# Layer 3's cross-attention: the values' product dealt in passes over four units, and the fifth piece of the probabilities handled first

### What is the reference?

```python
def _L3_xattn_ref(x, context, Wq, Wk, Wv, Wout, bout):
    HEADS, DIM_HEAD, ATTN_MATRIX_SCALE = 8, 128, 1.5
    SCALE = DIM_HEAD ** (-0.5)
    ...
    sim = jnp.einsum('hid,hjd->hij', qh, kh) * SCALE
    mean = jnp.mean(sim, axis=-1, keepdims=True)
    sim = (sim - mean) * ATTN_MATRIX_SCALE + mean
    attn = jax.nn.softmax(sim, axis=-1)
    out = jnp.einsum('hij,hjd->hid', attn, vh)
    ...
    return jnp.einsum('bni,iq->bnq', out, Wout) + bout
```

### What was edited?

Three things. The 15 passes of a group are dealt to the units of the next group as 4, 4, 4, 3 in place of 3, 3, 3, 6 (for the last head of a block as 5, 5, 5, 0 in place of 6, 6, 3, 0). The fifth piece is turned, rounded and subtracted ahead of the other four. And the semaphore `low_done` is split: `spill_done` tells that the fifth piece is subtracted (and `ps_b` free), `low_done` that the four pieces are; the turning of unit n now waits for `spill_done` of unit n-1 and for `low_done` of unit n-2, where it waited for all of unit n-1.

```diff
--- before.py
+++ after.py
@@ -1493,12 +1493,14 @@
         ps_a = ctx.enter_context(nc.psum_tensor(f"{p}_ps_a", [PART, 2, BLOCK], FP32))
         ps_b = ctx.enter_context(nc.psum_tensor(f"{p}_ps_b", [PART, BLOCK], FP32))
         ps_o = ctx.enter_context(nc.psum_tensor(f"{p}_ps_o", [PART, BLOCK], FP32))
-        names = ("x_cast", "x_ready", "s_ready", "less_ready", "prob_ready", "share_ready", "scaled_ready", "t_ready", "high_done", "low_done",
+        names = ("x_cast", "x_ready", "s_ready", "less_ready", "prob_ready", "share_ready", "scaled_ready", "t_ready", "high_done", "spill_done", "low_done",
                  "pv_done", "out_kept", "out_turned", "x_added")
-        (x_cast, x_ready, s_ready, less_ready, prob_ready, share_ready, scaled_ready, t_ready, high_done, low_done,
+        (x_cast, x_ready, s_ready, less_ready, prob_ready, share_ready, scaled_ready, t_ready, high_done, spill_done, low_done,
          pv_done, out_kept, out_turned, x_added) = (sem(n) for n in names)
         tokens = lambda j: slice(j * PART, (j + 1) * PART)
 
+        PASSES = [(c, v, p) for c in range(UCHUNKS) for v, p in ((0, 0), (0, 1), (1, 0))]
+
         def place(n):
 
             g, j = divmod(n, J)
@@ -1506,7 +1508,8 @@
 
         def pieces(u, j):
 
-            return (((0, 1), (2, 3), (4,), ()) if u == U - 1 else ((0,), (1,), (2,), (3, 4)))[j]
+            count = 5 if u == U - 1 else 4
+            return PASSES[count * j:count * (j + 1)]
 
         def former(n):
 
@@ -1536,7 +1539,9 @@
                 def turned(n):
                     pe.wait_ge(scaled_ready, n + 1)
                     if n:
-                        pe.wait_ge(low_done, n)
+                        pe.wait_ge(spill_done, n)
+                    if n >= 2:
+                        pe.wait_ge(low_done, n - 1)
                     late = n - FREE
                     if 4 <= late <= 7:
                         o.turn_tile(pe, late - 4, ps_b)
@@ -1544,26 +1549,24 @@
                         o.turn_logits(pe, ps_b)
                     if COLUMNS <= late <= COLUMNS + 1:
                         o.turn_columns(pe, late - COLUMNS, ps_b)
-                    for c in range(UCHUNKS):
+                    for c in (4, 0, 1, 2, 3):
                         rows = PART if c < 4 else ULAST
                         out = ps_a[:, n % 2, c * PART:(c + 1) * PART] if c < 4 else ps_b[0:ULAST, 0:PART]
                         mm = pe.transpose(out, scaled[:, n % 2, c * PART:c * PART + rows], m.ident[:])
                         if c >= 3:
                             mm.then_inc(t_ready, 1)
 
-                def weighted(b, u, chunks):
+                def weighted(b, u, passes):
                     at_u, g = u * UCHUNKS, b * U + u
-                    if u == 0 and chunks[:1] == (0,) and b:
+                    if u == 0 and b and passes[0] == PASSES[0]:
                         pe.wait_ge(x_added, b)
+                    pe.wait_ge(spill_done, J * (g + 1))
                     pe.wait_ge(low_done, J * (g + 1))
-                    for c in chunks:
+                    for c, v, q in passes:
                         rows = PART if c < 4 else ULAST
-                        (v_high, v_low), (p_high, p_low) = ((t[0:rows, at_u + c, :] for t in values),
-                                                            (t[0:rows, g % 2, c, :] for t in (prob_high, prob_low)))
-                        pe.matmul(ps_o[:], v_high, p_high, start=(u == 0 and c == 0), stop=False)
-                        pe.matmul(ps_o[:], v_high, p_low, start=False, stop=False)
-                        mm = pe.matmul(ps_o[:], v_low, p_high, start=False, stop=(u == U - 1 and c == UCHUNKS - 1))
-                    if u == U - 1 and UCHUNKS - 1 in chunks:
+                        mm = pe.matmul(ps_o[:], values[v][0:rows, at_u + c, :], (prob_high, prob_low)[q][0:rows, g % 2, c, :],
+                                       start=(u == 0 and (c, v, q) == PASSES[0]), stop=(u == U - 1 and (c, v, q) == PASSES[-1]))
+                    if u == U - 1 and passes[-1] == PASSES[-1]:
                         mm.then_inc(pv_done, 1)
 
                 def turn_out(b):
@@ -1584,7 +1587,7 @@
                             weighted(b, u, pieces(u, n % J))
                         if u == U - 1 and n % J == J - 1:
                             turn_out(b)
-                weighted(BLOCKS - 1, U - 1, tuple(range(UCHUNKS)))
+                weighted(BLOCKS - 1, U - 1, PASSES)
                 turn_out(BLOCKS - 1)
 
             @block.scalar
@@ -1607,10 +1610,10 @@
                     b, u, j = place(n)
                     half = (b * U + u) % 2
                     act.wait_ge(t_ready, 2 * n + 1)
+                    nc.scalar.activation(prob_high[0:ULAST, half, 4, tokens(j)], ps_b[0:ULAST, 0:PART], ACT.Copy).then_inc(high_done, 1)
+                    act.wait_ge(t_ready, 2 * n + 2)
                     nc.scalar.activation(prob_high[:, half, 0:4, tokens(j)], ps_a[:, n % 2, :].rearrange("p (c t) -> p c t", c=4),
                                          ACT.Copy).then_inc(high_done, 1)
-                    act.wait_ge(t_ready, 2 * n + 2)
-                    nc.scalar.activation(prob_high[0:ULAST, half, 4, tokens(j)], ps_b[0:ULAST, 0:PART], ACT.Copy).then_inc(high_done, 1)
 
                 def keep_out(b):
                     act.wait_ge(pv_done, b + 1)
@@ -1665,9 +1668,6 @@
                     b, u, j = place(n)
                     half, late = (b * U + u) % 2, n - FREE
                     dve.wait_ge(high_done, 2 * n + 1)
-                    dve.tensor_tensor(prob_low[:, half, 0:4, tokens(j)], ps_a[:, n % 2, :].rearrange("p (c t) -> p c t", c=4),
-                                      prob_high[:, half, 0:4, tokens(j)], ALU.subtract)
-                    dve.wait_ge(high_done, 2 * n + 2)
                     if 4 <= late <= 7:
                         o.keep_tile(dve, late - 4, ps_b)
                     if late == 9:
@@ -1675,7 +1675,10 @@
                     if COLUMNS <= late <= COLUMNS + 1:
                         o.keep_columns(dve, late - COLUMNS, ps_b)
                     dve.tensor_tensor(prob_low[0:ULAST, half, 4, tokens(j)], ps_b[0:ULAST, 0:PART],
-                                      prob_high[0:ULAST, half, 4, tokens(j)], ALU.subtract).then_inc(low_done, 1)
+                                      prob_high[0:ULAST, half, 4, tokens(j)], ALU.subtract).then_inc(spill_done, 1)
+                    dve.wait_ge(high_done, 2 * n + 2)
+                    dve.tensor_tensor(prob_low[:, half, 0:4, tokens(j)], ps_a[:, n % 2, :].rearrange("p (c t) -> p c t", c=4),
+                                      prob_high[:, half, 0:4, tokens(j)], ALU.subtract).then_inc(low_done, 1)
 
                 def add_out(b):
                     dve.wait_ge(out_turned, b + 1)
```

### What does the profiler show before the change?

The page is one execution under the profiler, slowest core; times in us unless marked ns, Lnnn a source line. Parts: engine busy times, 40 slices in busy tenths (PEclk is TensorE's granted clock), DMA queues, the critical chain, the costliest instruction groups (busy, mean ns, idle before and its releaser), DMA issues. The chain is left out here.

```text
span 1841.1 us, 26262 instructions
## 1 busy us (share of the span) xinstructions
PE 1655.7 (90%) x8535; PEld 1225.3 (67%) x8535; DVE 1205.4 (65%) x3351; ACT 933.5 (51%) x2281; POOL 485.7 (26%) x456
## 2 busy tenths in 40 slices
PE   5388895898899998999989999998999999989998
PEld 2266663677566665998966666665888888756554
DVE  6978757668356645378757677666777777655553
ACT  3855654555444444565643424224666666555443
POOL 4776651210100000144432000001554554410000
PEclk8598997899999999999999999999999999999999
DMA  3000000000878891000245646540000100021111
GB/s 112 1 13 1 1 1 17 31 1 1 195 149 153 152 160 44 6 1 4 47 142 133 150 82 141 111 116 11 13 1 1 24 1 1 1 92 41 40 41 41
DMA packets 58289, 104.81 MB, mean 57 GB/s; under 512 B 9375, under 2 KB 13447, under 8 KB 58152
## 3 DMA queue, kind: packets, MB, share of 16 engines
q1 hardware_dynamic: 57048, 101.89, 24.7%
q10 hardware_dynamic: 1104, 1.24, 0.3%
HBM read 100.68 MB, written 2.42 MB: 56 GB/s over the span
## 5 line engine op out<-in xcount | busy, mean ns | idle before, releaser
L775 PE MATMUL L_ffn_ps_acc<-L_ffn_hidden,L_ffn_down 128*128 128x512 f32 x640 | 325.9, 593 | 1.4 <-DVE L_ffn_hidden L905 1.0
L1721 POOL TENSOR_TENSOR room<-room,L_xattn_share 128x616 f32<-128x616 f32 x128 | 155.6, 1216 | 160.0 <-DVE L_xattn_share L1662 145.9
L838 ACT ACTIVATE L_ffn_middle<-L_ffn_ps_h 128x512 f32<-128x512 f32 x132 | 77.8, 598 | 165.3 <-PE L_ffn_ps_h L267 160.0
L265 PE MATMUL L_ffn_ps_h<-L_ffn_x_high,L_ffn_up_high 128*128 128x512 f32 x224 | 152.5, 681 | 6.6 <-POOL L_ffn_up_low L703 6.6
L265 PE MATMUL L_ffn_ps_h<-L_ffn_x_high_odd,L_ffn_up_high 128*128 128x512 f32 x224 | 152.3, 680 | 0.0
L896 DVE TENSOR_TENSOR L_ffn_gated<-L_ffn_middle,L_ffn_ps_h 128x512 f32<-128x512 f32 x132 | 90.5, 686 | 93.9 <-PE L_ffn_ps_h L267 53.5
L912 DVE TENSOR_TENSOR L_ffn_hidden<-L_ffn_middle,L_ffn_share 128x512 f32<-128x512 f32 x128 | 88.7, 709 | 94.9 <-ACT L_ffn_middle L845 79.6
L775 PEld LDWEIGHTS L_ffn_ps_acc<-L_ffn_hidden,L_ffn_down 128*128 128x128 f32 x640 | 118.2, 189 | 32.8 <-issue 5.8
L1610 ACT ACTIVATE L_xattn_prob_high<-L_xattn_ps_a 128x512 fp32r<-128x512 f32 x128 | 76.7, 599 | 116.6 <-PE L_xattn_ps_a L1550 116.6
L833 ACT ACTIVATE L_ffn_hidden<-L_ffn_middle 128x512 f32<-128x512 f32 x136 | 84.3, 631 | 94.3 <-PE L_ffn_ps_acc L775 48.5
L265 PE MATMUL L_xattn_ps_s<-L_xattn_keys_T_high,L_xattn_x_high 128*128 128x308 f32 x384 | 123.7, 322 | 7.0 <-DVE L_xattn_x_low L1648 3.3
(11 more groups left out here) (585 smaller groups left out, 4200.6 us busy)
## 6 DMA issues: line engine op xcount, KB each, us to landing
L_ffn_share<-L_ffn_shares SPq DMA_DIRECT2D x64, 512.0 KB, 11.2
L_ffn_share_rest<-L_ffn_shares SPq DMA_DIRECT2D x64, 512.0 KB, 15.5
L_ffn_share<-L_ffn_shares SPq DMA_DIRECT2D x32, 256.0 KB, 3.4
room<-L_ffn_ups SPq DMA_DIRECT2D x15, 512.0 KB, 5.8
L_ffn_down<-L_ffn_downs SPq DMA_DIRECT2D x6, 512.0 KB, 10.4
L_ffn_down<-L_ffn_downs SPq DMA_DIRECT2D x8, 256.0 KB, 5.2
l_cos<-dft_cos SPq DMA_DIRECT2D x1, 1024.0 KB, 5.6
l_sin<-dft_sin SPq DMA_DIRECT2D x1, 1024.0 KB, 7.6
```

The lines of the kernel that those rows point to most:

```text
L265: pe.matmul(out, w_high, x_high, start=True, stop=False)
L775: pe.matmul(ps_acc[:], down(c), hidden[:, n % HIDDEN, :], start=(c == 0), stop=(c == N - 1 and kind != "gelu")).then_inc(hid_used, 1)
L1721: pool.tensor_tensor(scaled[:, n % 2, :], prob[:, n % 2, :], share[:, n % 4, :].to_broadcast([PART, UNIT]), ALU.mult).then_inc(scaled_read ...
```

### What were the times without the change?

| what | value |
|---|---|
| median of three runs | 1843.74 us |
| the profiled execution, time / span of its profile | 1842.81 us / 1841.1 us |
| TensorE busy, whole span | 1655.7 us (90%) |
| stretch from 1290 to 1610 us (token stage of layer 3): TensorE busy | 306.46 of 320 us |
| same stretch: VectorE, ScalarE, GpSimd busy | 232.82, 200.08, 159.65 us |
| granted TensorE clock from 1330 to 1610 us | 1.00 in every window asked |
| L1610, rounding four pieces (ScalarE) | 599 ns each, x128 |
| L1668, subtracting four pieces (VectorE) | 691 ns each, x128 |
| L1677, subtracting the fifth piece (VectorE) | 281 ns each (median), x128 |
| L1613, rounding the fifth piece (ScalarE) | 0.27 us in the timeline |

### What was expected?

It took a loop through three engines, 2.33 us a unit against TensorE's 2.10, to set the pace of units with three passes. Saving 0.58 us in 32 groups, 18.6 us, less 1 us net, gave 1826 us, range 1819 to 1834.

### What happened to the run time?

The edit saved 1.5% of the run time.

The changed kernel took 1817.94 us (median of four runs, 1811.43 to 1819.67) against 1842.49 us for the kernel before in the same comparison: 24.55 us less. The ratio is 0.9854, with a 95% interval of 0.9835 to 0.9874. The profiled executions have spans of 1841.1 us before and 1816.9 us after.

What follows compares the result with a forecast made beforehand.

Steps and rivals of the forecast that it cites:

- A group should cost 9.09 us: Turning stage after the change: TensorE's work unchanged, so a group costs 4 x 2.10 + 3 x 0.23 = 9.09 us.
- The estimate of 1.3 us: What the next turning waits for after the change: turning, rounding and subtracting the fifth piece, some 1.3 us.
- Before, 244 matmuls in 40 us at 59 a group gave 9.67 us: Kernel before: a group's period taken from a matmul count, 9.67 us, so 0.58 us gained per group.
- The first and last groups change little: Start and end of the stage: little gain expected there, part of the 1 us net taken off.
- the sum of 0.58 a group: Whole stage: each of 32 groups falls from 9.67 to 9.09 us, 0.58 us each, 18.6 us in all.
- In the stretch of the routing VectorE may give back less: Groups beside the routing: VectorE is the limit there and may give back less, within the 1 us net taken off.
- the 18.6 of the forecast: Whole stage: the predicted gain of 0.58 us for each of 32 groups, before 1 us net was taken off.
- the 1 us that the forecast took off: Routing stretch and first and last groups: a net deduction of 1 us, as those stretches also idle more.
- The feed-forward starts as much earlier: Feed-forward after this stage: its start moves earlier by as much as the stage gains.
- Rounding the fifth piece first delays the four: ScalarE and VectorE: each group's first passes wait, 0.3 us in 32 groups beyond today's loss, ending at 1853 us; slower 0.03.

### Why was the prediction right in its mechanism and too small in its size?

**The cause.** A unit (128 tokens with one head; four of them are a group) turns its probabilities on TensorE in five pieces, and adds a share of the group's 15 passes, the matmuls with the values. In the kernel before, a unit's turning waited until VectorE had subtracted all five pieces of the unit before, though its four large pieces go to the other of two buffers. That closed a loop of turning, rounding and subtracting of 2.33 us, longer than TensorE's own 2.10 us in a unit with three passes. The main cause of the gain is that this wait was split, so that the four pieces no longer wait for the fifth, and wait for the four of the unit before last. The split alone, with the old order of the pieces and the old dealing, took 1818.71 us against 1843.30 before; the whole change took 1817.94 against 1842.49. GpSimd's scaling, which some rows name as what ended TensorE's wait, was left as it was in all of these.

Which half of the split is worth what, no run separates: that the four pieces are freed from the fifth, or that they reach back two units. In the steady units of the split alone VectorE was done with the four 0.12 to 0.16 us before the next turning started, about the 0.15 that lay before between the end of its last subtraction and the turning that waited for it; there the second unit of time is hardly used. In the changed kernel it is used at the start and the end of the stage, where turnings of the four start 0.2 to 0.5 us before the four of the unit before are subtracted, and in ten of the 24 units beside the routing, by 0.1 to 0.4 us.

The forecast was 1826 us with a range of 1819 to 1834, and the result lies 8 us below it and 1 us below the range. The forecast had the loop, its length and TensorE's own time right, and in its sum it gave the gain to the loop alone, which the runs bear out. What failed is the size: it priced every group as a plain one, with a period that was too short, and took 1 us off where the ends of the stage and the routing gave 6 more.

**"A group should cost 9.09 us": right.** Away from the ends of the blocks the groups took 9.07 to 9.17 us, with 9.09 the commonest value, and TensorE shows as busy in 40.00 of 40 us. The estimate of 1.3 us from a turning to the end of the fifth piece's subtraction came out too: 1.26 (1496.36 to 1497.62).

**"Before, 244 matmuls in 40 us at 59 a group gave 9.67 us": mis-sized.** This is the first step that failed. The spacing of the turnings gives 9.80 us in the plain groups. The loop and the six-pass unit that the forecast had worked out from the rows make 3 x 2.33 + 2.79 = 9.78, and it then took the smaller figure of a count. The counted window, 1450 to 1490 us, holds the end of a block, and the group there has 63 matmuls in 10.27 us, four of them to turn the block's output:

```profile
1461.87 0.60 PE L1572 MATMUL L_xattn_ps_o<-ident,room 128*128 128x128 f32 x4
```

The 21 plain groups gave 0.67 each instead of 0.58, 1.8 us more in all, and the three that carry a last head's passes 0.72, 0.4 us more.

**"The first and last groups change little": wrong, and the largest miss.** The loop cost most where TensorE had least to do. The first four units have no passes, and the last ones have no scores; both ran at the loop's 2.33 us, the very first at 2.59, and now run at about 1.6 and 1.45. The first four gave 3.20 us and the last three distances 2.64, where the sum of 0.58 a group had allowed 1.2: 4.7 us more. About 0.3 us of the first figure is not the loop's: with the dealing alone, which leaves it in place, these units took 9.32 us instead of 9.59. In the profiled execution of the kernel before, TensorE's granted clock was 0.50 (1.2 GHz) in the first 2 us from the first turning on; with the dealing alone it was 1.00 there.

**"In the stretch of the routing VectorE may give back less": wrong in direction.** The six groups beside which VectorE also works out the feed-forward's routing gave 5.02 us, 0.84 each instead of 0.58. With the dealing alone they gave 0.99 us, with the fifth piece first alone 0.96 (64.96 to 64.00), and with the split alone 4.77 (64.96 to 60.19). So there the split is what absorbs VectorE's longer operations.

Together these are 1.8 + 0.4 + 4.7 + 1.5 = 8.4 us more than the 18.6 of the forecast, which makes the 27.0 us that the stage lost; the 1 us that the forecast took off for the ends was of the wrong sign.

**"The feed-forward starts as much earlier": right, but not all of it reaches the end.** It starts 27.17 us earlier and is 3.0 us longer in the profiled pair, which leaves the 24.2 us between the spans. The 3.0 us lie in its first 16 us, where TensorE ran at 1.2 GHz behind a wait for VectorE, as the last section shows.

**The dealing** stands first in the change's description, but is a second, weaker cure for the same wait. Alone it took 1833.35 us against 1843.30: four passes bring TensorE's own work to the loop's 2.33 us, so a group costs 4 x 2.33 = 9.3 us instead of 9.8. With the split and the order, taking the dealing away gave 1816.32 us. The fifth piece first alone took 1835.86 us, with a loop of 2.23 us. The three gains, 24.6, 9.95 and 7.4 us alone, do not add to the 24.55 of the whole: together they can take away no more than the time that TensorE lost to this one wait.

**"Rounding the fifth piece first delays the four", the way to the slow side: not seen.** ScalarE starts the four pieces 0.75 us after the turning (1496.36 to 1497.11) where it started 0.67 after before, but with a whole unit to spare. Only the passes after the last turning of the stage wait for that subtraction, 0.81 us once.

**The Trainium skill** has both sides of this. Its page "Perfetto Trace Analysis", in the section "Matmuls", advises to rotate matmul groups through different banks of PSUM, the memory that TensorE writes to, so that their evacuation (reading the results out) overlaps the next group's matmuls. The kernel before had two buffers for the four pieces, but one semaphore for the whole chain, so no turning could start before the last subtraction of the unit before. With the split alone the next turning runs while VectorE subtracts the fifth piece (from 1500.38 us, until 1500.44), for 24.6 us in all; that the four pieces themselves overlap shows at the ends of the stage and beside the routing. The section "Optimization Strategy" of that page says that the same gap repeating on the engine that should be saturated can mean too few buffers. Here such a gap, 0.23 us in each unit with three passes, went without one buffer more.

### What carries over to other kernels?

When an engine that should be saturated shows the same small gap in each iteration, follow the wait around: add up the starts from one release to the next, over all engines, and compare the sum with that engine's own work in an iteration. If the loop passes through a buffer of which there are two, see whether the semaphore counts the buffer that is reused or everything of the iteration before; a semaphore per buffer can be worth more than reordering or evening out the work (here 24.6 us against 7.4 and 9.95). And price such a loop iteration by iteration, from the starts in the timeline: the start and the end of a stage, where the engine has the least work to hide it behind, can gain the most (here 0.7 to 0.9 us a unit, against 0.17 in the plain groups).

### What did the runs show of the hardware that was not expected?

The feed-forward's program is the same in all six kernels, but its length, from its first matmul to the end of the span, is not: 224.2 us before, 224.6 without the dealing, 225.9 with the split alone, 226.4 both with the dealing alone and with the fifth piece first alone, and 227.2 in the changed kernel. It goes with where a stretch falls in which TensorE is granted the lower of its two levels, 1.2 instead of 2.4 GHz. In each of the six such a stretch lies in the first 16 us, ahead of or behind a wait for VectorE's first result there. Windows (busy us and counts, then the granted clock as the third number from the end), and that wait as a row of the timeline, before:

```profile
1616.87:1621.87 5.00, 5.00 (x15) 3.96 (x16) 0.00 (x0) 0.38 (x1) 0.00 (x0) 0.66 0.62 202
1626.87:1631.87 5.00, 5.00 (x18) 2.96 (x17) 3.98 (x11) 4.32 (x7) 2.37 (x1) 1.00 0.12 43
...
1625.67 1.10 PE L775 MATMUL L_ffn_ps_acc<-L_ffn_hidden,L_ffn_first_down 128*128 128x512 f32 x2 [2.85 <-DVE L_ffn_hidden L912]
```

The changed kernel:

```profile
1589.70:1594.70 5.00, 4.33 (x18) 3.27 (x18) 0.00 (x0) 0.28 (x1) 0.00 (x0) 1.00 0.64 200
1599.70:1604.70 5.00, 5.00 (x10) 2.88 (x9) 4.16 (x11) 4.33 (x6) 2.37 (x1) 0.50 0.12 36
...
1598.59 2.05 PE L775 MATMUL L_ffn_ps_acc<-L_ffn_hidden,L_ffn_first_down 128*128 128x512 f32 x2 [4.57 <-DVE L_ffn_hidden L912]
```

Before, the opening ran at the lower level: matmuls of 512 columns follow each other by 0.43 us from 1617.25 and by 0.23 from 1620.59. That cost nothing, since TensorE then had to wait for VectorE anyway, until 8.80 us after its first matmul. In the changed kernel the opening ran at 2.4 GHz, TensorE idled longer, 4.57 us, the wait ended at nearly the same 8.89 us, and the clock was 0.50 from there to 1604.70, when TensorE again set the pace. All 3.0 us are lost there: by 1608.29 us, 18.59 after its first matmul, the changed kernel is where the kernel before was after 15.62.

The kernel without the dealing (224.6 us) has the low stretch in the opening, as before; the dealing alone and the fifth piece first alone (226.4) have it from the wait on, as the changed kernel; the split alone (225.9) has a short one on each side. So the three that opened at 2.4 GHz have the longer feed-forward, by 1.8 to 3.0 us against the two with the stretch in the opening alone. One execution of each kernel was profiled; what decides where the stretch falls, and whether it is the kernel or the execution, stays open.
